# Token routing by scattering rows to expert slots, batch by batch

**Profiler page.** How to read it: one execution, slowest core, us unless ns; L and a number is a source line. 1 busy time by engine, 2 the same in 40 slices (tenths; PEclk the granted TensorE clock), 3 DMA queues, 4 the chain that set the end, 5 groups by cost and what they waited for, 6 DMA issues and landing times.

```text
span 235.4 us, 4111 instructions
## 1 busy us (share of the span) xinstructions
PE 187.1 (79%) x1176; PEld 159.5 (68%) x1177; DVE 148.5 (63%) x531; ACT 116.3 (49%) x300; POOL 122.1 (52%) x139
## 2 busy tenths in 40 slices
PE   3774965872155899999799999979799788899970
PEld 2563854651155799999699887869688355778660
DVE  3595798876951477776575565557408945667842
ACT  2668886456502355655445454445300377654550
POOL 1354699430017777777777777766611111134380
PEclk9978597555555799999999999999999799799998
DMA  6999111020001221221112112121146300000022
GB/s 158 376 421 333 43 47 45 12 78 0 0 0 45 60 56 47 56 58 47 56 45 56 45 56 56 45 60 45 39 117 169 89 0 4 0 0 3 0 89 89
DMA packets 15001, 17.32 MB, mean 74 GB/s; under 512 B 1916, under 2 KB 12285, under 8 KB 14858
## 3 DMA queue, kind: packets, MB, share of 16 engines
q1 hardware_dynamic: 11962, 11.75, 15.5%
q0 software_dynamic: 2496, 5.12, 8.2%
q10 hardware_dynamic: 528, 0.26, 0.4%
HBM read 12.47 MB, written 4.65 MB: 73 GB/s over the span
## 4 chain that ended last, share of the span: by engine, by line
PE 42%; DVE 15%; DMA 13%; POOL 12%; ACT 8%; issue 7%; POOLq 0%; DVEq 0%; SPq 0%
DMA y_rows<-ys,dst_row 9%; PE bank L575 6%; POOL yb L385 5%; POOL y_rows L396 5%; PE bank L464 5%; PE bank L558 3%; PE bank L566 3%; PE bank L559 3%; PE bank L560 3%; PE bank L486 3%; ACT pr L722 2%; DVE pr L945 2%; PE bank L501 2%; DVE xg L1122 2%; PE bank L540 2%
## 5 line engine op out<-in xcount | busy, mean ns | idle before, releaser
L385 POOL DMA_INDIRECT yb<-xn_rows,src_row x39 | 37.7, 967 | 31.6 <-DVE src_row L1059 20.0
L396 POOL DMA_INDIRECT y_rows<-ys,dst_row x39 | 38.4, 984 | 14.4 <-DMA y_rows<-ys,dst_row 8.8
L346 POOL TENSOR_TENSOR rstd<-ve,power 128x4 f32<-128x4 f32 x20 | 21.4, 1073 | 40.0 <-DVE ve L910 40.0
L575 PE MATMUL bank<-down_sb,hid_t 128*128 (+1 forms) x234 | 34.1, 282 | 3.8 <-issue 2.3
L575 PEld LDWEIGHTS bank<-down_sb,hid_t 128*128 128x128 f32 (+1 forms) x234 | 29.2, 191 | 8.1 <-issue 7.7
L1088 DVE COPY ys<-bank 128x128 f32<-128x128 f32 x39 | 11.4, 291 | 33.7 <-PE bank L575 17.2
L795 ACT ACTIVATE hid_t<-bank 128x384 f32<-128x384 f32 x39 | 19.2, 492 | 24.4 <-PE bank L566 24.3
L558 PE MATMUL bank<-up_hi,rows_hi 128*128 x78 | 29.8, 383 | 1.1 <-issue 1.1
L791 ACT ACTIVATE xk<-bank 128x352 f32<-128x352 f32 x39 | 18.1, 463 | 23.3 <-PE bank L560 23.3
L559 PE MATMUL bank<-up_sb,rows_hi 128*128 x78 | 26.1, 334 | 0.0
L560 PE MATMUL bank<-up_hi,rows_lo 128*128 x78 | 26.1, 334 | 0.0
(11 more groups left out here) (156 smaller groups left out, 377.1 us busy)
## 6 DMA issues: line engine op xcount, KB each, us to landing
up_sb<-in_up_t SPq DMA_DIRECT2D x4, 704.0 KB, 8.1
yb<-y_rows SPq DMA_DIRECT2D x7, 256.0 KB, 3.5
xg<-in_x SPq DMA_DIRECT2D x4, 256.0 KB, 4.9
row_sb<-in_row_no SPq DMA_DIRECT2D x1, 1024.0 KB, 12.7
down_sb<-in_down_t SPq DMA_DIRECT2D x1, 1024.0 KB, 15.4
out_rows<-xh SPq DMA_DIRECT2D x4, 256.0 KB, 2.3
xn_rows<-xn SPq DMA_DIRECT2D x3, 256.0 KB, 2.3
yb<-xn_rows,src_row POOLq DMA_INDIRECT x39, 2.5
```

What stands on the lines that cost most here:

```text
L346: nc.gpsimd.tensor_tensor(rstd[n][:, row], ve[n][:, row], power[:], ALU.pow).then_inc(s[signal], 1)
L385: pool.indirect_dma_start(out=rows[b % ROWS], out_offset=None, in_=xn_dram, in_offset=bass.IndirectOffsetOnAxis(ap=src_row[:, b:b + 1], ax ...
L396: pool.indirect_dma_start(out=y_dram, out_offset=bass.IndirectOffsetOnAxis(ap=dst_row[:, b:b + 1], axis=0), in_=ys[b % RING][:], in_offset ...
L575: last = mm(ht_bank[par][:, HP:HP + D], hid_t[par][0:kk, c * P:(c + 1) * P], down_sb[0:kk, c, bass.ds(e, 1), :].rearrange("p o c -> p (o c)"),
```

**Timings so far.**

| | before |
|---|---|
| median of 3 runs | 236.66 us (235.11 to 239.14) |
| profiled execution | 237.5 us, span 235.4 us |
| PE busy | 187.1 us (79%) |
| DVE busy | 148.5 us (63%) |
| POOL busy | 122.1 us (52%) |
| ACT busy | 116.3 us (49%) |
| PE busy between 40 and 80 us | 23.3 us, granted clock 0.50 to 0.52 |
| PE busy between 80 and 160 us | 75.9 us, granted clock 1.00 |

**Reference program.**

```python
x = x + xattn(ctx, layernorm(x))        # L0, 77 context rows per batch
skip = layernorm(x)                     # the FFN's own input
xn = rms_norm(skip, norm_scale)
scores = einsum('bsd,ed->bse', xn, w_router)
_, ids = top_k(scores, 2)
c = take_along_axis(softmax(scores), ids)
h = einsum('bsd,ehd->bseh', xn, w_up);  val, gate = split(h, 2)
y = einsum('bseh,edh->bsed', val * silu(gate), w_down)   # 8 experts, H = 352
x = x + sum(y[ids] * c) + skip
x = x + xattn2(layernorm(x), ctx)       # L1
x = x + channel_mix(layernorm(x))
```

**Patch.** Rows are no longer gathered by an inverse permutation. Each expert has a region of slots in memory; as soon as a batch is routed, a running count of pairs gives each pair its slot (`rank`, `a_pos`), and GpSimd scatters the batch's rows there, eight indirect DMAs per batch, each row with its pair number and first expert behind it (130 words). After three batches at least 17 blocks are full; their addresses are listed first (`early_list`), the rest after the fourth batch (`late_list`). In the loop the sync engine loads a block by an address in a register with a plain DMA, eight blocks ahead, and VectorE works out the destination rows of the block (`target`). GpSimd does only the result scatters there. The loop over blocks is written out instead of a hardware loop, part of the work for the skip connection (`skip0`) moves into it, and the stagger of the first stage is 8.5 instead of 3.3. The results of both experts of a row lie next to each other, and one DMA per batch loads them.

```diff
+EARLY_BATCHES = B - 1
+EARLY = (K * S * EARLY_BATCHES - E * (P - 1) + P - 1) // P
+LATE = BLOCKS - EARLY
+REGION = T + P
...
+LAG0, LAG1 = 8.5, 3.0
...
+        slots_dram = nc.dram_tensor("slots", [SLOT_ROWS, XW], F32).ap()
+        y_dram = nc.dram_tensor("y_rows", [K * (T + SPARES * P), D], F32).ap()
...
+            def load_rows(b):
+                if b >= PLACES:
+                    sp.wait_ge(s["b_xt_mm"], b - PLACES + 1)
+                    sp.wait_ge(s["b_dst"], b - PLACES + 1)
+                row = sp.value_load(block_row[0:1, b:b + 1], min_val=0, max_val=SLOT_ROWS - P)
+                sp.dma_start(xb[b % PLACES][:], slots_dram[bass.ds(row, P), :]).then_inc(rows_in[b % PLACES], 16)
+            for n in range(EARLY_BATCHES):
+                sp.wait_ge(dispatched[n], 16 * K * G)
+            sp.wait_ge(s["list_done"], 1)
+            for b in range(PLACES):
+                load_rows(b)
+            sp.wait_ge(s["pads_at"], 1)
+            for e in range(E):
+                row = sp.value_load(pad_row[0:1, e:e + 1], min_val=0, max_val=E * REGION - P)
+                sp.dma_start(slots_dram[bass.ds(row, P), :], spare_rows[e * P:(e + 1) * P, :]
+                             ).then_inc(s["spare_out"], 16)
+            for b in range(PLACES, EARLY):
+                load_rows(b)
+            for n in range(EARLY_BATCHES, B):
+                sp.wait_ge(dispatched[n], 16 * K * G)
+            sp.wait_ge(s["spare_out"], 16 * (E + 1))
+            sp.wait_ge(s["list_done"], 2)
+            for b in range(EARLY, BLOCKS):
+                load_rows(b)
...
+            def dispatch(n, j):
+                if j == 0:
+                    pool.wait_ge(s["pos_done"], n + 1)
+                t, k = divmod(j, K)
+                at = k * G + t
+                pool.indirect_dma_start(
+                    out=slots_dram, out_offset=bass.IndirectOffsetOnAxis(ap=pos[:, n, at:at + 1], axis=0),
+                    in_=xr[n][:, t, :], in_offset=None,
+                ).then_inc(dispatched[n], 16)
+            def part(j):
+                return lambda n: dispatch(n, j)
+            front = at_times([(6.0, rstd0), (21.0, rstd_xn)] + [(31.0 + 1.25 * j, part(j)) for j in range(K * G)], LAG0)
+            front += [(at, e, low_up) for e, at in enumerate((11, 12, 13, 15, 16, 17, 22, 23))]
+            for stage, n in in_order(front):
                 stage(n)
-            def gather(b):
-                if b >= ROWS:
-                    pool.wait_ge(s["b_xt_mm"], b - ROWS + 1)
-                pool.indirect_dma_start(
-                    out=rows[b % ROWS], out_offset=None, in_=xn_dram,
-                    in_offset=bass.IndirectOffsetOnAxis(ap=src_row[:, b:b + 1], axis=0),
-                ).then_inc(rows_in[b % ROWS], 16)
+            for n in range(B):
+                rstd_y(n)
+                skip_terms(n)
             def scatter(b):
-                if b >= LAG:
-                    pool.wait_ge(ys_out[(b - LAG) % RING], 16 * ((b - LAG) // RING + 1))
-                    pool.sem_inc(s["ys_free"], 1)
-                pool.wait_ge(s["b_y"], 1 + b + 1)
+                pool.wait_ge(s["b_y"], b + 1)
                 pool.indirect_dma_start(
                     out=y_dram, out_offset=bass.IndirectOffsetOnAxis(ap=dst_row[:, b:b + 1], axis=0),
                     in_=ys[b % RING][:], in_offset=None,
                 ).then_inc(ys_out[b % RING], 16)
-            pool.wait_ge(xn_out, 16 * (B + 1))
-            pool.wait_ge(s["src_done"], 1)
-            for b in range(AHEAD):
-                gather(b)
-            pool.wait_ge(s["dst_done"], 1)
             for b in range(BLOCKS):
-                if b + AHEAD < BLOCKS:
-                    gather(b + AHEAD)
                 scatter(b)
...
+            def rank(n):
+                if n == 0:
+                    pe.wait_ge(s["small_in"], 16)
+                pe.wait_ge(s["hot_done"], n + 1)
+                if n:
+                    pe.wait_ge(s["pos_done"], n)
+                    pe.wait_ge(s["counted"], n)
+                if n >= EARLY_BATCHES:
+                    pe.wait_ge(s["list_done"], 1)
+                def each_tile(a):
+                    return a.rearrange("p (o e) -> p o e", o=1)
+                mm(rank_psum, before, hot16[:, n * G:(n + 1) * G, :], start=True, stop=False, skip_group_check=True)
+                if n:
+                    mm(rank_psum, ones_pp, each_tile(counts[:, n - 1, :]).to_broadcast([P, G, E]),
+                       start=False, stop=False, skip_group_check=True)
+                for t in range(G - 1):
+                    mm(rank_psum[:, t + 1:G], ones_pp, each_tile(hot16[:, n * G + t, :]).to_broadcast([P, G - 1 - t, E]),
+                       start=False, stop=False, skip_group_check=True)
+                mm(rank_psum, ones_pp, each_tile(home_part).to_broadcast([P, G, E]), start=False, stop=True,
+                   skip_group_check=True).then_inc(s["pre_mm"], 1)
...
+            back = 31.0 + LAG0 * (EARLY_BATCHES - 1)
+            front = at_times(((8.0, t_xh), (10.2, qs), (15.5, t_pr), (17.2, pv), (23.0, t_xn), (25.2, router),
+                              (29.3, rank)), LAG0)
+            front += [(back, 0, early_total), (back + 2, 0, spread), (back + LAG0, 1, late_total), (back + LAG0 + 2, 1, spread)]
+            for stage, n in in_order(front):
                 stage(n)
-            prefix = banks[0][:, 0:TILES * E]
-            pe.wait_ge(s["small_in"], 16)
-            pe.wait_ge(s["hot_done"], B)
-            hot2d = hot16[:].rearrange("p t e -> p (t e)")
-            mm(banks[1][:, 0:P], hot2d, m16[:, M_ONES:M_ONES + P], start=True, stop=True).then_inc(s["prefix_mm"], 1)
-            mm(prefix, m16[:, M_BEFORE:M_BEFORE + P], hot2d, start=True, stop=False)
...
-            for c in range(COLS):
-                if c % (COLS // PARTS) == 0:
-                    pe.wait_ge(s["inrow_done"], c // (COLS // PARTS) + 1)
-                last = mm(banks[3][:, 0:2 * BLOCKS], row_sb[:, :, c], marks[:, :, :, c],
-                          start=(c == 0), stop=(c == COLS - 1))
-            last.then_inc(s["inv_mm"], 1)
...
-            pe.wait_ge(s["expert_done"], 1)
-            pe.wait_ge(s["dst_done"], 1)
+            pe.wait_ge(s["list_done"], 2)
...
+            for b in range(2, BLOCKS):
+                e_of[b] = expert_of(b)
+                up(b, b % 2, e_of[b])
+                if b + 2 < BLOCKS:
+                    t_rows_of(b + 2)
+                down(b - 2, b % 2, e_of.pop(b - 2))
+                t_hid(b - 1, (b - 1) % 2)
...
+            def skip0(n, t):
+                if t == 0:
+                    act.wait_ge(s["skip_terms"], n + 1)
+                last = nc.scalar.activation(skip[n][:, t, :], x1[n][:, t, :], ACT.Identity,
+                                            bias=offset[n][:, t:t + 1], scale=gain[n][:, t:t + 1])
+                if t == G - 1:
+                    last.then_inc(s["skip"], 1)
...
+                if SKIP_FROM <= b < SKIP_FROM + TILES:
+                    skip0(*divmod(b - SKIP_FROM, G))
...
+            def a_pos(n):
+                dve.wait_ge(s["pre_mm"], n + 1)
+                ranks = rank_psum.rearrange("p (o t) e -> p o (t e)", o=1).to_broadcast([P, K, G * E])
+                step(v.tensor_tensor(pos_m[:], ranks, hot[:, :, n * G:(n + 1) * G, :].rearrange("p k t e -> p k (t e)"),
+                                     ALU.mult))
+                with nc.allow_low_precision("whole numbers, of which all but one are zero"):
+                    v.tensor_reduce(pos[:, n], pos_m[:].rearrange("p k (t e) -> p (k t) e", e=E), axis=AX.X, op=ALU.add
+                                    ).then_inc(s["pos_done"], 1)
...
-            v.tensor_tensor(in_block[:], block_no, over(blk_h[:], BLOCKS), ALU.is_equal
-                            ).then_inc(s["block_done"], 1)
-            dve.wait_ge(s["block_done"], 1)
-            v.tensor_tensor(marks[:, 0], in_block[:], over(col_no, BLOCKS), ALU.mult).then_inc(s["marks0_done"], 1)
-            dve.wait_ge(s["row_no_in"], 16)
-            for part in range(PARTS):
-                cols = slice(part * COLS // PARTS, (part + 1) * COLS // PARTS)
-                v.tensor_tensor(row_sb[:, :, cols], row_sb[:, :, cols], over(row_h[:, cols], P), ALU.is_equal
-                                ).then_inc(s["inrow_done"], 1)
...
+            def move_y(b):
                 dve.wait_ge(s["b_dn"], b + 1)
-                dve.wait_ge(s["ys_free"], b + 1)
-                v.tensor_copy(ys[m][:], ht_bank[par][:, HP:HP + D]).then_inc(s["b_y"], 1)
+                if b >= RING:
+                    dve.wait_ge(ys_out[b % RING], 16 * (b // RING))
+                v.tensor_copy(ys[b % RING][:], ht_bank[b % 2][:, HP:HP + D]).then_inc(s["b_y"], 1)
+            def target(b):
+                m = b % PLACES
+                dve.wait_ge(rows_in[m], 16 * (b // PLACES + 1))
```

(155 more changed lines are left out.)

277 lines of the change are left out of this document (123 added, 154 removed).

**Forecast.** It took the loop to be bound by GpSimd's gather and scatter per block, and its start by the wait for gathered rows. 8.5 + 2.6 - 1 - 1.5 + 3 gave about 12 us gained: 225 us, range 216 to 234 us.

**After the run.** The kernel now needs 4.8% more time.

The changed kernel is slower. Its median is 248.34 us (four runs, 246.41 to 250.96) against 237.03 us of the kernel before (four runs, 235.11 to 239.14); the ratio is 1.048, 95% interval 1.032 to 1.064. Some executions of a kernel take longer than the rest; medians are of all executions, ratios of the faster ones alone, and the profiled execution of the changed kernel (250.96 us, span 249.0 us) is one of the longer ones.

A forecast was written before the change was run, and what follows sets the result against it.

The forecast's parts named there:

- The step that failed: Before the loop: first batch has its slots at about 31 us, early rows are out at about 66 us.
- The term expected as 2.6 us gained: Start of the loop: after landing and block load the first rows are there at 71 us, 2.6 us earlier.
- The strongest way to no gain: First stage: wider stagger delays first slots to 45 us, loop fed at about 84 us, 236 us; no own chance given.
- The loop's pace: In the loop: without gathers TensorE takes over from GpSimd, and 18 blocks gain 0.47 us each, 8.5 us.
- The issue time of a dispatch scatter: GpSimd's queue before the loop: 0.967 us and some 0.3 us of gap each; three batches need 30 us.
- VectorE's target rows and ScalarE's skip work: In the loop: VectorE's added instruction and ScalarE's skip work cost 1.5 us.
- The late first result scatter: In the loop: GpSimd is kept until about 84 us, result buffers about run out, costing 1 us.
- The 3 us from less waiting on scatters at the end: End of the loop: less waiting on scatters gains 3 us.

**Why the prediction was wrong.**

**The outcome's main cause.** The kernel is slower because the rows of the first blocks reach memory late: the loop's first load waits for GpSimd's scatters of three batches, the last of which has landed at 85.1 us, so the first result comes at 97.0 us instead of 82.1 us. Two things make that up. GpSimd issues one scatter per 1.26 us, in order, and 24 of them need 30 us before the loop may begin; the old way needed 13 us from the end of the last batch's routing (56.8 us) to the first gather (69.7 us). And the first stage's order gives GpSimd the slots of the second and third batch late. With the changed kernel put back into the order of the kernel before, routing ended 21 us earlier, but the kernel gained only 7 us (241.18 us), with GpSimd's scatters back to back from 46.8 us on and the first load right behind the 24th. With the wait cut to 16 scatters on top of that, the first result came at 80.75 us; the kernel took 237.62 us, since the fifth result then waited for GpSimd's first result scatter, behind the other 16.

**The step that failed** is "if the first batch has its slots at about 31 us, with the norms between them the early rows are out at about 66 us". The 31 us is a number from the list of times in the code, not from the trace. In the kernel before, VectorE's last step of routing the first batch stands at 43.10 us:

```profile
43.10 0.19 DVE L994 TENSOR_TENSOR hot<-hot 128x32 f16<-128x32 f32 x1
```

In the changed kernel the first slots came at 43.1 us, those of the second and third batch at 58.0 and 69.5 us, and the last early scatter was issued by 83.8 us. Of the 17.8 us between 66 and 83.8 us, 12.4 us are the later first scatter (43.4 instead of 31 us). The other 5.4 us are a longer way from there: 40.4 us instead of 35 us, as the norms in GpSimd's queue and their waits took about 9 us, not 5 us, and a scatter of the fourth batch stood among the 24. The term expected as 2.6 us gained was 14.9 us lost at the first result. The 2.6 us also rest on a misreading: the gather that landed at 73.63 us was the second, and TensorE transposed the first block at 72.37 us, so the same reasoning gave about 1.3 us.

**Why the later slots were late.** The wide stagger is not what made the first batch late: with the order of the kernel before, its slots came at 45.9 us. It delays the batches behind it. An engine takes its steps in the order of its list, so a wide stagger puts a late step of one batch ahead of an early step of the next. TensorE in the changed kernel shows it (start us, duration us, instruction):

```profile
34.59 1.71 PE L534 MATMUL bank<-router_s,xt 128*128 128x8 f32 x8
36.15 2.06 PE L521 MATMUL bank<-v,pt 77*128 77x128 f32 x8
```

The attention product of the second batch (L521) starts at 36.15 us because the router of the first (L534) stands ahead of it, which waits for the whole chain of norms; in the kernel before that product started at 28.40 us. VectorE repeats this: it adds the second batch's product at 39.31 us, right after it has picked the experts of the first. So one batch's chain stands behind the other's. The kernel before with that order alone, and none of the rest of the change, took 258.31 us, and routed its last batch at 77.85 us instead of 56.62 us. TensorE's granted clock may add to it (0.59 between 20 and 40 us, 0.79 in the kernel before); no run separates that from the order.

**The strongest way to no gain** that the prediction named was this case: slots at 45 us, rows feeding the loop at about 84 us. It was priced at 236 us, and all outcomes that are not faster had a chance of 0.18, so the range ended below the result. By the prediction's own terms, a start 11 us later instead of 2.6 us earlier gives about 239 us, not 236 us. The price lacked two more things. The start was 14.9 us later, not 11 us; and the sync engine's writes of spare rows, which the prediction doesn't mention at all, cost 5.6 us in the loop, part of it at TensorE's lower clock behind the wait. Issued by ScalarE, which is idle then, they cost nothing in the loop: 78.8 us from first to last result, not 84.4 us, and 233.58 us in all where the order of before alone gave 241.18 us. Even so a gain over the kernel before is not shown (ratio 0.989, interval 0.977 to 1.001). The Trainium skill, "Perfetto Trace Analysis", section "DMA Optimizations", says that balancing DMAs over the engines that can issue them may help if the bottleneck is the generation of descriptors, where the issuing engine looks busy. The runs agree that moving the writes helps, by 7.6 us, but of the sync engine's 1.30 us from write to write 0.77 us are not the DMA instruction: they load the address and work on registers.

**What was right.** The loop's pace: 18 blocks with 0.47 us each, 8.5 us, against 9.0 us measured without the gap; GpSimd's alternating gather and scatter were the bound there, and without the gathers TensorE is, at 2.08 us per block. The issue time of a dispatch scatter was right too (1.26 against 1.27 us).

**What came out smaller.** VectorE's target rows and ScalarE's skip work were to cost 1.5 us in the loop; the pace is 2.08 us with both, so nothing. The late first result scatter, at 99.52 us, was to cost 1 us and cost nothing: no copy of a result waited for a buffer. The 3 us from less waiting on scatters at the end did not come: from the last copy of a result to the landing of the first combined load it takes 6.9 us, before 6.7 us.

**What to carry to other kernels.**

Work moved off a loop's bottleneck engine is not gone if the same engine has to do as much ahead of the loop: add up what stands in its queue between the first input it can act on and the first thing the loop waits for. Take the moment of that first input from the trace, never from the times by which a schedule was sorted. And where small DMAs whose addresses are read from memory share a queue with the loads of a loop, 1.1 to 1.3 us each here, try them on an engine that is idle then.

**What the runs showed that was not expected.**

Issuing a plain DMA at an address that is first loaded into a register is not cheap. In the changed kernel the sync engine took 9.63 us for eight spare writes and 8.35 us for eight block loads, over 1 us each, nearly as long as GpSimd's 1.26 us for an indirect one. ScalarE took 9.32 us for the same eight writes. The DMA instruction itself is the smaller part of that (median 0.53 us for a write and 0.34 us for a load, against 0.96 us of GpSimd for an indirect one); the rest loads the address from memory (0.27 us) and works on registers. In the Trainium skill, "DMA: Bandwidth & Descriptors", section "SWDGE vs HWDGE vs iDMA", the path of the sync engine and ScalarE is said to have faster setup than GpSimd's. The trace agrees for the DMA instruction alone; with the load of the address in the same queue the difference is small.

An engine with less to do can cost more: GpSimd was busy for 113.7 us in the changed kernel and 122.1 us before, yet it delays the changed kernel more, since its work now stands ahead of the loop.
